# DLRM tower on one core: fp32 matmuls in eight clumps a pair of tiles, two pairs selected while the tables load, packing issued by one queue

## The edit

The list of work is rebuilt. Steps of selection get a running number over all pairs, and the first two pairs' steps are taken table by table: both pairs' first step, both pairs' second, then the rest of pair 0 and of pair 1. After that fp32 work on PE stands in clumps, four a tile: one group of transposes, two pieces of products of the tile before, and at most a few MLP parts; the fp32 part of the first layer comes last in its sum instead of first, next to the clump. The second layer's two halves stand in different clumps. The last tile's four clumps come after all selection and take in the first layer of the last pair but one. All 12 packing DMAs of a tile are issued by SP, except for the last tile. Raw tables are loaded into three places used in turn, so table k waits until table k-3 has been split; before, each had a place of its own. The ids of every step remain one contiguous run.

```diff
-SPREAD_PITCH = COLS
+SPREAD_PITCH = COLS + 4
 SPREAD_SLOTS = 2
 HOT_SLOTS = 3
-PAIR_CHUNKS = sum(n for _, n in STEPS)
-CHUNK_AT = [sum(n for _, n in STEPS[:q]) for q in range(len(STEPS))]
+SELECTIONS = [(0, 0), (1, 0), (0, 1), (1, 1), (0, 2), (0, 3), (1, 2), (1, 3)]
+FAST_STEPS = BATCH // COLS * len(STEPS)
+SELECTIONS += [(i, q) for i in range(2, BATCH // COLS) for q in range(len(STEPS))]
+CHUNKS_BEFORE = [sum(STEPS[q][1] for _, q in SELECTIONS[:u]) for u in range(len(SELECTIONS) + 1)]
+STAGES = 3
...
-BY_SP, BY_ACT = (0, 1, 4, 5, 6, 7, 8, 9), (2, 3, 10, 11)
 LAST_BY_SP, LAST_BY_ACT, LAST_BY_POOL = (0, 1, 4, 5), (2, 3, 10, 11), (6, 7, 8, 9)
+PACK = 16 * len(PLACED)
...
 def chunks_of(i, q):
 
-    out = [("select", i, q, c) for c in range(STEPS[q][1])]
-    u = i * len(STEPS) + q + SPREAD_SLOTS
-    return out[:6] + ([("spread", u)] if u < PAIRS * len(STEPS) else []) + out[6:]
-
-
-def evictions(i, q):
-    return [("evict", i, q, 0), ("evict", i, q, 1)]
-
-
-def products_of(t, at):
-
-    return [(at + p, [("products", t, p)] + ([("copy", t, p // 4)] if p % 4 == 3 else []) + ([("pack", t)] if p == 7 else []))
-            for p in range(PIECES)]
+    u = step_of(i, q)
+    out = [("select", u, c) for c in range(STEPS[q][1])]
+    more = [("spread", u + SPREAD_SLOTS)] if u + SPREAD_SLOTS < len(SELECTIONS) else []
+    return out[:6] + more + out[6:] + [("evict", u, 0), ("evict", u, 1)]
+def products_of(t, g):
+    out = [("products", t, 2 * g), ("products", t, 2 * g + 1)]
+    return out + ([("copy", t, g // 2)] if g % 2 else [])
+def clump(t, g):
+    before, after = [], []
+    i, second = divmod(t, 2)
+    if t == TILES - 1:
+        before = {1: [("split", i - 1), ("hidden1", i - 1, 0), ("hidden1", i - 1, 1)],
+                  2: [("hidden1", i - 1, 2), ("hidden1", i - 1, 3)]}.get(g, [])
+        after = {0: [("hidden2", i - 2, 1), ("out", i - 2)], 2: [("hidden2", i - 1, 0)],
+                 3: [("hidden2", i - 1, 1), ("out", i - 1)]}.get(g, [])
+    elif second and i >= 1:
+        before = {3: [("split", i - 1), ("hidden1", i - 1, 0)]}.get(g, [])
+    if second and 2 <= i < PAIRS - 1:
+        after = {0: [("hidden2", i - 2, 1)], 1: [("out", i - 2)]}.get(g, [])
+    if not second and i >= 2:
+        before = {0: [("hidden1", i - 2, 1)], 1: [("hidden1", i - 2, 2)], 2: [("hidden1", i - 2, 3)]}.get(g, [])
+        after = {3: [("hidden2", i - 2, 0)]}.get(g, [])
+    return before + [("group", t, g)] + (products_of(t - 1, g) if t else []) + after
...
+    out += weave(chunks_of(0, 0) + chunks_of(1, 0),
+                 {3: [("table", 3)], 7: [("table", 4)], 11: [("table", 5)], 16: [("table", 6)]})
+    out += weave(chunks_of(0, 1) + chunks_of(1, 1),
+                 {3: [("table", 7)], 4: clump(0, 0), 7: [("table", 8)], 8: clump(0, 1), 11: [("table", 9)],
+                  12: clump(0, 2), 15: clump(0, 3)})
+    out += chunks_of(0, 2) + chunks_of(0, 3) + [("w1",)]
+    out += weave(chunks_of(1, 2) + chunks_of(1, 3), {1: clump(1, 0), 6: clump(1, 1), 11: clump(1, 2), 17: clump(1, 3)})
+    for g in range(NGROUPS):
+        out += clump(2, g)
+    for i in range(2, PAIRS):
+        out += weave(chunks_of(i, 0) + chunks_of(i, 1), {4 * g + 4: clump(2 * i - 1, g) for g in range(NGROUPS)})
+        out += weave(chunks_of(i, 2) + chunks_of(i, 3), {at: clump(2 * i, g) for g, at in enumerate((4, 8, 13, 17))})
+    for g in range(NGROUPS):
+        out += clump(TILES - 1, g)
+    out += [("dense", PAIRS - 1)] + [step for g in range(NGROUPS) for step in products_of(TILES - 1, g)]
+    out += [("split", PAIRS - 1)]
     out += [("hidden1", PAIRS - 1, c) for c in range(HC1)] + [("hidden2", PAIRS - 1, c) for c in range(HC2)]
     return out + [("out", PAIRS - 1)]
...
-        raw8_a = vecs[:, 2:4, :, :].rearrange("p s b n -> p (s b n)")[:, 0:6 * 8 * D].rearrange("p (k d) -> p k d", k=6)
-        raw8_b = products_all[:, :, :].rearrange("p m b -> p (m b)")[:, 0:3 * 8 * D].rearrange("p (k d) -> p k d", k=3)
+        stage = products_all[:, :, :].rearrange("p m b -> p (m b)")[:, 0:STAGES * 8 * D] \
+            .rearrange("p (k d) -> p k d", k=STAGES)
...
+            if STAGES <= k < 9:
+                engine.wait_ge(s_lo, k - STAGES + 1)
...
-                for n in BY_SP if t < TILES - 1 else LAST_BY_SP:
+                for n in range(len(PLACED)) if t < TILES - 1 else LAST_BY_SP:
                     pack_part(sp, t, n).then_inc(s_pack[t % 2], 16)
 
             sp.dma_start(ids_all[:, :, :], ids_gather).then_inc(s_ids, 16)
-            for q in range(3):
-                if q < 2:
-                    load_spread(sp, q)
-                for k in range(3 * q, 3 * q + 3):
-                    load_table(sp, k)
-            load_table(sp, 9)
+            load_spread(sp, 0)
+            for k in range(3):
+                load_table(sp, k)
+            load_spread(sp, 1)
             load_dense(0)
+            for k in range(3, 10):
...
+                first = use_of(unit, c) >= LAST_USES
+                return nc.tensor.matmul(mlp_bank(use_of(unit, c))[:, 0:COLS], w1_dense[:, c * P:(c + 1) * P],
+                                        dense[:, unit % DENSE_SLOTS, :], start=first, stop=not first)
...
-                if use < LAST_USES:
-                    dense_part(unit, c)
                 for k, rows in enumerate(CHUNK_SIZES):
                     for n, (w, x) in enumerate(((w1_hi, packed_hi), (w1_lo, packed_hi), (w1_hi, packed_lo))):
                         last = nc.tensor.matmul(dst, w[0:rows, k, c * P:(c + 1) * P], x[0:rows, k, :],
-                                                start=False, stop=k == NPAIRCHUNKS - 1 and n == 2)
+                                                start=use < LAST_USES and k == 0 and n == 0,
+                                                stop=use >= LAST_USES and k == NPAIRCHUNKS - 1 and n == 2)
+                if use < LAST_USES:
+                    last = dense_part(unit, c)
...
-            def pack(t):
-                act.wait_ge(s_g_act, 2 * t + 2)
-                act.wait_ge(s_g_dve, 2 * t + 2)
-                if t >= 2 and t % 2 == 0:
-                    act.wait_ge(s_packed_lo, t // 2)
-                for n in BY_ACT if t < TILES - 1 else LAST_BY_ACT:
-                    pack_part(act, t, n).then_inc(s_pack_act[t % 2], 16)
+            def pack_last():
+                t = TILES - 1
+                act.wait_ge(s_g_act, 2 * TILES)
+                act.wait_ge(s_g_dve, 2 * TILES)
+                for n in LAST_BY_ACT:
+                    pack_part(act, t, n).then_inc(s_pack_act, 16)
```

More of the change, by code:

```diff
@@ L77, in weight_rows @@
                 yield k, row + (n - n0) * (m1 - m0) + (m - m0), pair_row(a, b)
[L80 to L89, removed]
-def chunks_of(i, q):
-    out = [("select", i, q, c) for c in range(STEPS[q][1])]
-    u = i * len(STEPS) + q + SPREAD_SLOTS
-    return out[:6] + ([("spread", u)] if u < PAIRS * len(STEPS) else []) + out[6:]
@@ L99, in evictions @@
-def evictions(i, q):
-    return [("evict", i, q, 0), ("evict", i, q, 1)]
-def products_of(t, at):
-    return [(at + p, [("products", t, p)] + ([("copy", t, p // 4)] if p % 4 == 3 else []) + ([("pack", t)] if p == 7 else []))
-            for p in range(PIECES)]
-def plan():
-    out = [("table", k) for k in range(3)] + [("lead",)]
[L114 to L139, removed]
@@ new lines, in step_of @@
+def step_of(i, q):
+    return SELECTIONS.index((i, q))
+def chunks_of(i, q):
+    u = step_of(i, q)
[21 more added lines that the diff above has]
+    return before + [("group", t, g)] + (products_of(t - 1, g) if t else []) + after
@@ new lines, in plan, with weave @@
+def plan():
+    def weave(chunks, clumps):
+        out, n = [], 0
+        for step in chunks:
+            out.append(step)
+            if step[0] == "select":
+                n += 1
+                out += clumps.get(n, [])
+        return out
+    out = [("table", k) for k in range(3)] + [("lead",)]
+    out += weave(chunks_of(0, 0) + chunks_of(1, 0),
[14 more added lines that the diff above has]
+    out += [("split", PAIRS - 1)]
@@ L146, with evicted @@
 EVICTS = [step[1:] for step in PLAN if step[0] == "evict"]
[L149 to L155, removed]
+def evicted(u, s):
+    return EVICTS.index((u, s)) + 1
 def use_of(unit, k):
@@ L181, in dlrm_tower @@
         ids_all = sb("ids_all", [P, TILES, FEATURES], i32)
-        spread = sb("spread", [P, SPREAD_SLOTS, WIDEST, SPREAD_PITCH], i32)
+        spread = sb("spread", [P, SPREAD_SLOTS, WIDEST * SPREAD_PITCH], i32)
         onehot = sb("onehot", [P, HOT_SLOTS, WIDEST * COLS], f32r)
@@ L225, in dlrm_tower @@
         s_g, s_g_act, s_g_dve = sem("s_g"), sem("s_g_act"), sem("s_g_dve")
-        s_pack, s_pack_act = [sem(f"s_pack{s}") for s in range(2)], [sem(f"s_pack_act{s}") for s in range(2)]
-        s_pack_pool = sem("s_pack_pool")
+        s_pack = [sem(f"s_pack{s}") for s in range(2)]
+        s_pack_act, s_pack_pool = sem("s_pack_act"), sem("s_pack_pool")
```

(91 more changed lines are left out.)

## The program it belongs to

```python
e = jnp.stack([tbl_0[ids[:, 0]], tbl_1[ids[:, 1]], ..., tbl_25[ids[:, 25]]], axis=1)   # 2048 x 26 x 128, fp32
all_vecs = concatenate([dense_proj[:, None, :], e], axis=1)                             # 2048 x 27 x 128
interactions = einsum('bnd,bmd->bnm', all_vecs, all_vecs)
rows, cols = triu_indices(27, k=1)
z = concatenate([dense_proj, interactions[:, rows, cols]], axis=1)                      # 128 + 351
h = concatenate([z, dense_proj], axis=1)                                                # 607
h = maximum(h @ W_top1 + b_top1, 0)        # 512
h = maximum(h @ W_top2 + b_top2, 0)        # 256
y = h @ W_top3                             # 1
```

## Baseline

| | before |
|---|---|
| time, median of 3 runs | 456.68 us (456.44 to 458.6) |
| profiled execution, its own time / its span | 453.13 us / 450.9 us |
| mean granted PE clock | 0.913 |
| busy: PE / VectorE / ScalarE / GpSimd | 369.3 / 206.1 / 197.5 / 259.0 us |
| chain that ended last | PE 73%, ScalarE 8%, DMA issue by ScalarE 7%, VectorE 5%, DMA 3% |
| indirect DMAs on GpSimd (L331) | 256, 999 ns each, and 75.0 us of idle time between them that ended with no wait ("issue") |
| copy of one group of transposes (L467, ScalarE) | 1,226 ns each |
| packing DMAs issued by ScalarE (L263) | 0.65 to 1.5 us of its queue each, four a tile |
| last matmul of selection | ends near 390 us |

### Profiler output for the unedited kernel

The page is one execution under the profiler, slowest core; times in us unless marked ns, Lnnn a source line. Parts: engine busy times, 40 slices in busy tenths (PEclk is TensorE's granted clock), DMA queues, the critical chain, the costliest instruction groups (busy, mean ns, idle before and its releaser), DMA issues.

```text
span 450.9 us, 14025 instructions
## 1 busy us (share of the span) xinstructions
PE 369.3 (82%) x6208; PEld 333.3 (74%) x6208; DVE 206.1 (46%) x374; ACT 197.5 (44%) x348; POOL 259.0 (57%) x268
## 2 busy tenths in 40 slices
PE   0577798599968999599959998799959996868727
PEld 0577697499958898589859997689949995757626
DVE  1687675457433745166424744275416752020110
ACT  2244654445534644455433643564435553530412
POOL 6777777777777777377745776377636760000020
PEclk9988999889997999899988999899979999865959
DMA  8997433334243333243232333233322421010010
GB/s 206 259 258 234 120 85 84 101 99 106 68 104 95 91 79 90 53 123 77 57 100 65 99 72 92 75 92 78 88 54 81 102 63 18 4 19 0 3 19 1
DMA packets 23555, 39.63 MB, mean 88 GB/s; under 512 B 6374, under 2 KB 14562, under 8 KB 23496
## 3 DMA queue, kind: packets, MB, share of 16 engines
q0 software_dynamic: 8320, 16.82, 14.8%
q1 hardware_dynamic: 9512, 11.66, 10.7%
q10 hardware_dynamic: 5664, 10.27, 7.6%
HBM read 35.61 MB, written 0.01 MB: 79 GB/s over the span
## 4 chain that ended last, share of the span: by engine, by line
PE 73%; ACT 8%; ACTq 7%; DVE 5%; DMA 3%; issue 3%; SPq 1%; DVEq 0%
PE bank_s L358 35%; PE bank_g L389 10%; ACTq L263 7%; PE bank_m L418 7%; PE bank_t L373 7%; PE bank_m L433 6%; ACT vecs L467 5%; PE bank_m L396 4%; DVE products L620 3%; DMA vecs<-in_tbl 2%; PE bank_s L418 1%; PE bank_m L444 1%; DVE onehot L608 1%; ACT hidden L545 1%; DVE lo L593 1%
## 5 line engine op out<-in xcount | busy, mean ns | idle before, releaser
L331 POOL DMA_INDIRECT gathered<-in_tbl,ids_all x256 | 255.8, 999 | 113.1 <-issue 75.0
L608 DVE TENSOR_SCALAR onehot<-spread,row 125x768 fp32r<-125x768 int32 (+1 forms) x272 | 146.6, 559 | 170.3 <-PE bank_s L358 160.9
L358 PE MATMUL bank_s<-onehot,hi 125*128 125x256 f32 x656 | 188.5, 316 | 22.9 <-DVE onehot L608 17.1
L358 PE MATMUL bank_s<-onehot,lo 125*128 125x256 f32 x656 | 170.7, 289 | 0.0
L358 PEld LDWEIGHTS bank_s<-onehot,hi 125*128 125x128 f32 x656 | 130.2, 198 | 27.9 <-issue 22.8
L358 PEld LDWEIGHTS bank_s<-onehot,lo 125*128 125x128 f32 x656 | 130.6, 199 | 0.6
L467 ACT ACTIVATE vecs<-bank_t 128x512 f32<-128x512 f32 x64 | 78.5, 1226 | 28.5 <-PE bank_t L373 23.6
L433 PE MATMUL bank_m<-hidden,w_sb 128*128 128x256 f32 x112 | 39.2, 511 | 29.0 <-ACT hidden L545 29.0
L467 ACT ACTIVATE vecs<-bank_s 128x256 f32<-128x256 f32 (+1 forms) x112 | 48.6, 610 | 28.1 <-issue 26.7
L545 ACT ACTIVATE hidden<-bank_m,small 128x256 f32<-128x256 f32 x42 | 19.8, 471 | 87.2 <-PE bank_m L418 33.1
L389 PE MATMUL bank_g<-vecs 128*26 128x26 f32 x4096 | 51.4, 189 | 5.2 <-issue 3.8
(11 more groups left out here) (44 smaller groups left out, 169.0 us busy)
## 6 DMA issues: line engine op xcount, KB each, us to landing
spread<-in_ids_select ACTq DMA_DIRECT2D x22, 384.0 KB
gathered<-in_tbl,ids_all POOLq DMA_INDIRECT x256
vecs<-in_tbl SPq DMA_DIRECT2D x6, 448.0 KB
products<-in_tbl SPq DMA_DIRECT2D x3, 448.0 KB
dense<-in_dense_t SPq DMA_DIRECT2D x8, 128.0 KB, 2.5
spread<-in_ids_select ACTq DMA_DIRECT2D x8, 128.0 KB
packed<-products SPq DMA_DIRECT2D x16, 64.0 KB
spread<-in_ids_select SPq DMA_DIRECT2D x2, 384.0 KB
```

Source lines behind the costliest of these rows:

```text
L331: pool.indirect_dma_start(out=gathered[:, t % 2, SLOT_OF_GROUP[g] + j, :], out_offset=None, in_=tables[f - 1][:, :], in_offset=bass.Indire ...
L358: last = nc.tensor.matmul(dst[:, at:at + COLS], part[0:SEL_P, c * D:(c + 1) * D], onehot[0:SEL_P, number % HOT_SLOTS, j * COLS:(j + 1) * C ...
L608: nc.vector.tensor_scalar(onehot[0:SEL_P, number % HOT_SLOTS, 0:n * COLS].rearrange("p (k b) -> p k b", k=n), spread[0:SEL_P, u % SPREAD_S ...
```

## Expected

The prediction took PE to bound the kernel from 90 us on, with GpSimd about as near a bound after the change. Its terms: 457 - 40 - 19 + 3 - 15 + 7 = 393 us, range 378 to 414.

## On the chip

The edit saved 7.8% of the run time.

| | before | after |
|---|---|---|
| time, median | 456.56 us (453.27 to 458.6) | 420.44 us (418.72 to 422.95) |
| span of the profiled execution | 450.9 us | 416.9 us |
| mean granted PE clock | 0.913 | 0.959 |

The ratio of after to before is 0.922 (95% interval 0.915 to 0.929), so the change takes 36 us off. The forecast was 393 us, 378 to 414. Ratios are formed from the executions within 1.5% of the fastest of each kernel, so in the experiments they can differ from the quotient of the two medians.

The account below looks back on a forecast made before the run.

Parts of the forecast that it names:

- the largest term: Layer two's second half, six pairs: no PE stop (4.8 us) and no low clock after it (1.9 us), 40 us less.
- The step that failed: PE's returns from fp32 work, about 25 a pair cut to 8: 17 x 0.19 = 3.2 us a pair, 19 us less.
- The 3 us for GpSimd: Gathers in the six pairs: 40 us a pair makes GpSimd as near a bound as PE, 3 us back.
- The start: Before pair 2: selecting two pairs as tables come fills PE's idle time, though table loads wait for splits; 15 us less.
- The tail: After selection: packing of tile 13 takes about 10 us before pair 6's first layer, some covered; 7 us lost.
- The way to end slower: Three-place table loads and one packing queue stall PE 12 us at the start, 8 us a pair: 460 us; slower 0.02.

## Afterwards

### Why the prediction was wrong

It had the direction and named the largest term, but promised 64 us where 36 came. Pairs 2 to 7 are the six pairs of tiles whose work is in its steady order; PE is TensorE.

**Main cause of the gain: four of each tile's twelve packing DMAs no longer issued by ScalarE.** In the kernel before, with that part changed alone, the time fell from 453.4 to 409.1 us, 44 us, more than the whole change gives (39 us against the two shortest executions of the kernel before). Twice a pair ScalarE issued four DMAs, 3.2 to 3.8 us, once VectorE's two copies, 1.2 us, were done; the copies and the activation for which PE waited, 4.8 us a pair, stood behind one of these groups. On ScalarE's timeline of the kernel before (start us, us, what), after which PE goes on at 234.89 us:

```profile
228.35 3.49 ACTq L263 DMA_DIRECT2D packed<-products  x4
231.94 1.68 ACT L467 ACTIVATE vecs<-bank_s 128x256 f32<-128x256 f32 x4 [3.84 <-issue]
233.38 1.24 ACT L467 ACTIVATE vecs<-bank_t 128x512 f32<-128x512 f32 x1
234.39 0.45 ACT L545 ACTIVATE hidden<-bank_m,small 128x256 f32<-128x256 f32 x1
```

Without the issues PE waits 1.0 us a pair, and its work apart from waits falls from 44.9 to 42.8 us a pair as the granted clock in that stretch goes from 0.94 to 1.00. Put back into the changed kernel, the issues cost 22 us (442.1 us; 18 us by its two shortest executions).

- The prediction took 4.8 us of stop and 1.9 us of low clock off six pairs, 40 us. Measured with the packing moved alone: 33 us in pairs 2 to 7, where a stop of 1.0 us stayed, and outside them, where the prediction counted nothing, 3 us before and 7.5 us after. The mechanism was right. It credited the two halves of layer two standing a clump apart as well; moving the packing alone gave these 44 us without that.
- **The step that failed: 17 places a pair fewer where PE returns from fp32 to fp32r work, priced at 0.19 us each, 3.2 us a pair, 19 us in all.** With packing on SP alone and the old plan of 25 returns, PE without its waits needs 42.8 us a pair; in the changed kernel, with 8 returns and the split of the packed products moved a clump earlier, 42.3, both at clock 1.00. So 17 returns fewer gave 0.6 us a pair, 3 us in all. A return by itself isn't free: with pieces of products in twos instead of singly, 7 fewer gave 1.1 us a pair, 0.16 us each. Between the kernels with 25 and 8 returns selection did get 1.9 us a pair shorter, 0.15 us for each of the 13 returns that led to it (the other four led to layer one). But other work took 1.4 us of that back, transposes above all with 1.2 us: the clumps put them ahead of products, and there four of them take 0.54 us from start to start instead of 0.35. The prediction took the price where PE comes back to selection, took it for four places too many, and counted the change of shape inside a clump as nothing.
- **What it left out: the waits that clumps make.** PE then does three to five chunks of selection in a row, each wanting a one-hot, and VectorE gets copies and splits in the same moments. PE waited 10.4 us for the split of the packed products ahead of layer one and 8.4 us for one-hots in pairs 2 to 7; with packing on SP alone and the old plan, 5.8 us in all. With the split moved a clump earlier the time was 410.4 us, 10 less. Because of these waits pairs 2 to 7 are 10 us longer (273.5 us) than under the old plan with the same packing (263.2 us), although PE's work apart from waits is no longer (42.7 against 42.8 us a pair).
- The 3 us for GpSimd weren't there: no wait of PE for a gather shows in the trace of the changed kernel.
- The start was forecast at 15 us less. Pair 2 began 10.9 us earlier, and in two other executions with the same plan up to there 7.8 and 8.5 us. Most of it is the order of selection: 5 to 8 us against the old plan with packing on SP, 6 to 9 us when the order was undone. So this term was 4 to 7 us too large.
- The tail was forecast 7 us longer, because packing of tile 13 starts where selection ends. Against the old plan with packing on SP alone it is 7.0 us longer (60.3 against 53.3 us), and the trace of the changed kernel shows the stop: SP's twelve issues take 8.9 us from where selection ends, and PE waits 6.9 us for what they pack. Against before the tail is 0.5 us shorter, as moving the packing had taken 7.5 us off first. On SP's and PE's timelines of the changed kernel (start us, us, what):

```profile
356.37 8.92 SPq L274 DMA_DIRECT2D packed<-products  x12
368.75 0.58 PE L433 MATMUL bank_m<-packed_hi,w_hi 128*128 128x256 f32 x1 [6.90 <-DVE packed_lo L640]
```

- The way to end slower, 460 us, adds the tail's 7 us to a sum that holds them already (393 + 12 + 48 = 453). It didn't come: pair 2 began earlier than before, and PE's waits in pairs 2 to 7 were 3.1 us a pair, for VectorE.

Put together, from the profiled executions: 453 - 44 (packing) - 8 (start) + 10 (pairs 2 to 7 in clumps) + 7 (tail) = 418 us, measured 419. This divides the measured difference, it doesn't check it a second time. Not settled: why the waits spread over many places when the packing goes back to ScalarE in the new order.

### What to carry to other kernels

Ask of every DMA issue which engine it stands on and what compute waits behind it: eight issues a pair on ScalarE, 0.65 to 1.5 us each, cost 44 us of 453. The Trainium skill, "DMA: Bandwidth & Descriptors", section "Issuing engines are not separate DMA queues", says that issuing from several engines saves only the sequencer's time. These runs agree in that packing from SP alone moved no less data (95 GB/s in pairs 4 to 6, 81 before), and show that the saving is a loss where that sequencer also feeds the engine that bounds the kernel. The rest of the change took 14 us off while ScalarE went on packing (456 to 442 us) and added 11 us once it didn't (409 to 420 us), so what a part is worth has to be measured on top of the others. And when small work is put into clumps, look at who supplies the engine between clumps, and price the changes of shape inside one: here 17 returns fewer were worth 0.6 us a pair and the waits they brought 2 us.

### What the runs showed that was not expected

- PE's cost of fp32 work depends on what follows it: four 128x128 transposes took 0.35 us from start to start ahead of fp32r selection and 0.54 us ahead of 26-column products.
- With ScalarE issuing packing DMAs too, one such issue took up to 1.36 us of SP's queue and 1.52 us of ScalarE's; with SP alone none of its 184 took more than 0.88 us (median 0.68 us, 0.73 before).
- Stops of 1.0 us, with packing on SP alone, left the granted clock of pairs 4 to 6 at 1.00, where it was 0.94 with stops of 4.8 us. In between it isn't clear-cut: of six waits of 1.7 or 1.8 us ahead of layer one in the changed kernel, two were followed by the lower level (granted clock 0.50 at 196 and at 332 us; two dense matmuls took 0.84 us, 0.43 elsewhere) and four were not. The Trainium skill, "TensorE: Matmul & The Clock Gate", section "What's actually happening", says that the gate follows how busy PE has been; the trace agrees in that the shorter stops keep the clock, 1.00 against 0.94.
